# First layer of a feature-interaction network: the b tile replaced by a copy and a turned copy of y tile 0

## The edit

The b tile, its selection matrix, its matmul and its copy by ScalarE go. ScalarE copies y tile 0 into `ysame`; SyncE turns that copy by 16 partitions into `yrot` by two DMAs. The four products of the first layer are y0 with `yrot` and y2, y1, y3 with `ysame`; the squares of the 32 fields go through `raw16` and `p16`. The field turns and the weights are rearranged to match. The orders on TensorE, ScalarE, VectorE and GpSimd are new.

```diff
@@ weights
+L1_WITH = (None, 2, 1, 3)
@@ SyncE
+            def turn_y(c):
+                sp.wait_ge(s_ysame, c + 1)
+                sp.dma_start(yrot[0:P - TURN, :], ysame[TURN:P, :]).then_inc(s_yrot, 16)
+                sp.dma_start(yrot[P - TURN:P, :], ysame[0:TURN, :]).then_inc(s_yrot, 16)
...
+                    rotate(c, g % 2)
+                    if live(c + 1):
+                        turn_y(c + 1)
@@ GpSimd, an iteration
                 rest_by_pool(c, B)
...
+                rest_by_pool(c, Z)
...
                 rest_by_pool(c, X)
+                rest_by_pool(c, Y)
+                rest_by_dma(c, E)
...
-                rest_by_pool(c, Y)
-                rest_by_dma(c, E)
-                rest_by_pool(c, Z)
@@ TensorE, an iteration
-            if live(c - 2):
-                use_rest(c - 2, Z, last=True)
             if live(c - 1):
-                use_round(c - 1, X)
+                use_round(c - 1, Z)
...
             if live(c - 1):
-                use_round(c - 1, Y)
+                pe.wait_ge(s_whole, c)
+                nc.tensor.matmul(before, w2w[:, :], whole[:, YS, :], start=False, stop=False).then_inc(s_wused, 1)
                 use_rest(c - 1, A)
             if live(c + 1):
                 pe.wait_ge(s_stack, c + 2)
-                nc.tensor.matmul(misc[:, :], sel[:, YS, :], stack[:, 1 - parity, :],
-                                 start=True, stop=True).then_inc(s_bgen, 1)
                 if live(c - 1):
-                    pe.wait_ge(s_whole, c)
+                    pe.wait_ge(s_product[E], c)
                 make_y(1, 0)
             if live(c - 1):
                 use_round(c - 1, E)
                 use_round(c - 1, B)
+                dense_step()
+                use_rest(c - 1, Z)
+                use_round(c - 1, Y)
+                use_round(c - 1, X)
+                dense_step()
             if live(c):
...
                 use_round(c, A, first=True)
-            if live(c - 1):
-                pe.wait_ge(s_whole, c)
-                nc.tensor.matmul(before, w2w[:, :], whole[:, YS, :], start=False, stop=False).then_inc(s_wused, 1)
-                dense_step()
-                use_round(c - 1, Z)
-                use_rest(c - 1, Y)
-                use_rest(c - 1, B)
-                dense_step()
             if live(c + 1):
                 pe.wait_ge(s_p16, c + 2)
                 nc.tensor.matmul(misc[:, :], w16[:, :], p16[:, :], start=True, stop=False)
+            if live(c - 1):
+                use_rest(c - 1, B)
+            if live(c + 1):
...
                 make_y(1, 1)
...
                 make_y(1, 2)
+            if live(c - 1):
+                use_rest(c - 1, X)
+            if live(c + 1):
                 use_l1(0)
...
                 make_y(1, 3)
-            if live(c - 1):
-                use_rest(c - 1, X)
-            if live(c + 1):
-                for j in range(1, YS):
-                    use_l1(j)
+                for n in range(1, YS):
+                    use_l1(n)
             if live(c - 1):
                 use_rest(c - 1, E)
+                use_rest(c - 1, Y, last=True)
@@ ScalarE, an iteration (x, the rounding of E, and the stack's copy stay ahead)
             if live(c - 2):
-                act.wait_ge(s_used[Z], c - 1)
+                act.wait_ge(s_used[Y], c - 1)
...
             if live(c + 1):
-                act.wait_ge(s_bgen, c + 2)
-                nc.scalar.copy(bsb[:, 1 - parity, :], misc[:, :]).then_inc(s_b, 1)
-            if live(c):
-                round_part(c, A)
-            if live(c + 1):
+                act.wait_ge(s_y, (c + 1) * YS + 1)
+                nc.scalar.copy(ysame[:, :], ytile(0, 1 - parity)).then_inc(s_ysame, 1)
                 act.wait_ge(s_raw16, c + 2)
                 for to in (again16, high16):
                     nc.scalar.copy(p16[to, :], raw16).then_inc(s_high16, 1)
             if live(c):
+                round_part(c, A)
                 round_part(c, B)
+            if live(c):
+                round_part(c, X)
+                round_part(c, Y)
+                round_part(c, Z)
...
-            if live(c):
-                round_part(c, Z)
-                round_part(c, Y)
-                round_part(c, X)
@@ VectorE, an iteration (z1 stays first)
-            if live(c - 1):
-                if not live(c) and past(c - 1):
-                    dve.wait_ge(s_wused, c - 1)
-                nc.vector.tensor_tensor(whole[:, YS, :], ytile(0, 1 - parity), xr[:, 1 - parity, 0, :], ALU.mult).then_inc(s_whole, 1)
-            if live(c):
-                dve.wait_ge(s_x, 2 * c + 2)
-                product(c, A, parity)
             if live(c - 2):
...
                     nc.vector.tensor_tensor(z2[:, :], sum2, z2[:, :], ALU.add).then_inc(s_z2, 1)
+            if live(c):
+                dve.wait_ge(s_x, 2 * c + 2)
+                product(c, A, parity)
             if live(c + 1):
-                dve.wait_ge(s_b, c + 2)
-                make_l1(0)
-                nc.vector.tensor_tensor(raw16, ytile(0, 1 - parity)[EXTRA_Y, :], bsb[EXTRA_B, 1 - parity, :], ALU.mult)\
-                  .then_inc(s_raw16, 1)
+                dve.wait_ge(s_ysame, c + 2)
+                nc.vector.tensor_tensor(raw16, ytile(0, 1 - parity)[0:FIELDS, :], ysame[0:FIELDS, :], ALU.mult).then_inc(s_raw16, 1)
...
-                for k in (X, Y, Z):
-                    product(c, k, parity)
-            if live(c + 1):
-                for j in range(1, YS):
-                    make_l1(j)
-            if live(c):
+                product(c, X, parity)
+            if live(c + 1):
+                make_l1(0)
+            if live(c):
+                product(c, Y, parity)
+                product(c, Z, parity)
+            if live(c + 1):
+                for n in range(1, YS):
+                    make_l1(n)
+            if live(c):
+                if not live(c + 1):
+                    dve.wait_ge(s_wused, c)
+                nc.vector.tensor_tensor(whole[:, YS, :], ytile(0, parity), xr[:, parity, 0, :], ALU.mult).then_inc(s_whole, 1)
                 product(c, E, parity)
```

More of the change, by code:

```diff
@@ L35 @@
 TURN = 16
-Y_TURN = (((0, 7), (0, 6), (1, 5), (1, 15)), ((1, 8), (0, 12), (0, 15), (1, 3)),
[3 rows of a table removed]
-B_TURN = ((0, 6), (1, 3), (0, 15), (1, 0), (0, 12), (1, 13), (0, 0), (1, 14))
-EXTRAS = 24
-EXTRA_Y, EXTRA_B = slice(0, EXTRAS), slice(32, 32 + EXTRAS)
+Y_TURN = (((0, 10), (0, 9), (0, 2), (0, 5)), ((1, 3), (0, 11), (1, 9), (0, 6)),
[3 rows of a table added]
+L1_WITH = (None, 2, 1, 3)
 GROUP_YX = (((1, 2, 3), (0,)), ((1, 2, 3), (1,)), ((1,), (2, 3)), ((2,), (2, 3)), ((3,), (2, 3)), ((0,), (1, 2, 3)))
@@ L126, in dlrm_tower @@
         identb = sb("identb", [P, P], BF16)
-        sel = sb("sel", [PARTS * FIELDS, YS + 1, P], BF16)
+        sel = sb("sel", [PARTS * FIELDS, YS, P], BF16)
         w1t = sb("w1t", [P, YS + 1, CIN])
         w16 = sb("w16", [P, CIN], F32R)
+        second = sb("second", [FIELDS, 1])
         w2h = sb("w2h", [P, SPLITS, CIN], F32R)
@@ L135, in dlrm_tower @@
         stack = sb("stack", [PARTS * FIELDS, 2, N], BF16)
-        again16, low16, high16 = (slice(at, at + EXTRAS) for at in (32, 64, 96))
+        again16, low16, high16 = (slice(at, at + FIELDS) for at in (32, 64, 96))
         p16 = sb("p16", [P, N], F32R)
-        bsb = sb("bsb", [P, 2, N])
+        ysame = sb("ysame", [P, N])
+        yrot = sb("yrot", [P, N])
         xr = sb("xr", [P, 2, XS, N])
@@ L155, in dlrm_tower @@
         ysb = land[0:1, :, :].rearrange("p f d -> p (f d)")[:, 0:NB]
-        h1, h2 = whole, bsb
+        h1 = whole
+        h2 = land.rearrange("p f d -> p (f d)")[:, NB:NB + MT2 * N].rearrange("p (k n) -> p k n", n=N)
         def flat(tiles):
@@ L163, in dlrm_tower @@
         head_rest = [raw[:, i, :].rearrange("p (f d) -> p f d", f=FIELDS) for i in range(2)]
-        sel32 = flat(raw[0:PARTS * FIELDS, 2:4, :])[:, 0:(YS + 1) * P].rearrange("p (j n) -> p j n", n=P)
+        sel32 = flat(raw[0:PARTS * FIELDS, 2:4, :])[:, 0:YS * P].rearrange("p (j n) -> p j n", n=P)
         ybank = ctx.enter_context(nc.psum_tensor("ybank", [P, YS + 1, N], F32))
@@ L206, in dlrm_tower @@
         s_stack = sem("s_stack")
-        s_bgen = sem("s_bgen")
-        s_b = sem("s_b")
+        s_ysame = sem("s_ysame")
+        s_yrot = sem("s_yrot")
         s_y = sem("s_y")
@@ L269, in move @@
                 sp.dma_start(emb[:, :, :], land[:, :, :]).then_inc(s_emb, 16)
[L271 to L275, removed]
-                for g in range(PER_TILE):
-                    rotate(t * PER_TILE + g, g % 2)
-                    if g == MOVE_AT:
+            turn_y(0)
+            for t in range(TILES):
+                for g in range(PER_TILE):
+                    c = t * PER_TILE + g
+                    rotate(c, g % 2)
+                    if live(c + 1):
+                        turn_y(c + 1)
+                    if g == MOVE_AT and t < TILES - 1:
                         move(t + 1)
```

(76 more changed lines are left out.)

## What the kernel has to compute

```python
e = jnp.stack([tbl_f[ids[:, f]] for f in range(32)], axis=1)       # 1024 x 32 x 64
x1 = relu(einsum('bhd,bmd,ohm->bod', e, e, W1) + b1)               # 128 rows out
nxt, direct1 = x1[:, :64], x1[:, 64:]
direct2 = relu(einsum('bhd,bmd,ohm->bod', nxt, e, W2) + b2)        # 128 rows out
z = sum(concat([direct1, direct2], axis=1), axis=-1)               # 1024 x 192
y = mlp(concat([z, dense_ctx], axis=1))                            # 208 -> 512 -> 256 -> 1
```

## The kernel as it stood

| | |
|---|---|
| median of 3 runs (lowest to highest) | 2203.86 us (2203.41 to 2206.22) |
| profiled execution, its own time | 2205.06 us |
| span in the profile | 2203.3 us |
| granted TensorE clock, mean | 0.998 |
| TensorE (PE) busy | 2137.9 us, 97% |
| VectorE (DVE) busy | 1888.2 us, 86% |
| GpSimd (POOL) busy | 1875.6 us, 85% |
| ScalarE (ACT) busy | 1586.0 us, 72% |

### One profiled run, no edit

How to read it: one execution, slowest core, us unless ns; L and a number is a source line. 1 busy time by engine, 2 the same in 40 slices (tenths; PEclk the granted TensorE clock), 3 DMA queues, 4 the chain that set the end, 5 groups by cost and what they waited for, 6 DMA issues and landing times.

```text
span 2203.3 us, 24806 instructions
## 1 busy us (share of the span) xinstructions
PE 2137.9 (97%) x8428; PEld 1436.0 (65%) x8428; DVE 1888.2 (86%) x1950; ACT 1586.0 (72%) x1816; POOL 1875.6 (85%) x1052
## 2 busy tenths in 40 slices
PE   0999999999999999999999999999999999999999
PEld 0566666666666666666666666666666666666665
DVE  2889899889998899888898889988898888998882
ACT  1776777777776777767777777777777778777663
POOL 7888898898998899888898889889898887777772
PEclk9999999999999999999999999999999999999999
DMA  3667767677666776677766686677776676666662
GB/s 80 161 148 168 182 150 154 144 187 168 150 150 151 181 169 150 148 164 167 165 151 147 167 189 143 150 155 175 169 160 145 149 184 162 146 142 144 151 140 55
DMA packets 113200, 339.33 MB, mean 154 GB/s; under 512 B 22641, under 2 KB 23409, under 8 KB 110130
## 3 DMA queue, kind: packets, MB, share of 16 engines
q0 software_dynamic: 47360, 226.53, 51.4%
q1 hardware_dynamic: 65714, 111.22, 15.7%
HBM read 11.56 MB, written 0.00 MB: 5 GB/s over the span
## 4 chain that ended last, share of the span: by engine, by line
PE 95%; POOL 1%; DMA 1%; DVE 1%; issue 1%; ACT 1%; SPq 0%
PE misc L405 20%; PE acc L414 20%; PE acc L422 20%; PE acc L415 20%; PE ybank L400 5%; PE acc L480 5%; POOL emb L289 1%; PE misc L466 1%; PE misc L488 1%; PE misc L458 1%; PE ybank L380 1%; DMA xr<-xr 1%; DVE raw L643 1%; PE misc L380 0%; ACT xr L563 0%
## 5 line engine op out<-in xcount | busy, mean ns | idle before, releaser
L313 POOL TENSOR_TENSOR low<-raw,high 128x1024 fp32r<-128x1024 f32 (+1 forms) x512 | 1424.2, 2785 | 149.1 <-PE acc L422 114.9
L558 ACT CAST high<-raw 128x1024 fp32r<-128x1024 f32 (+1 forms) x512 | 565.4, 1152 | 311.9 <-DVE raw L643 307.1
L643 DVE TENSOR_TENSOR raw<-ybank,xr 128x1024 f32<-128x1024 f32 (+1 forms) x512 | 671.9, 1353 | 21.1 <-DMA xr<-xr 9.5
L414 PE MATMUL acc<-high,w2h 128*128 128x512 f32 x1152 | 516.4, 448 | 0.0
L405 PE MATMUL misc<-whole,w1t 128*128 128x512 f32 x1024 | 484.0, 595 | 0.0
L643 DVE TENSOR_TENSOR sums<-ybank,xr 128x1536 f32<-128x1536 f32 x256 | 447.4, 1748 | 9.5 <-DMA minus<-sums 8.3
L415 PE MATMUL acc<-high,w2l 128*128 128x512 f32 x1152 | 454.3, 394 | 0.0
L556 ACT ACTIVATE minus<-sums 128x1536 fp32r<-128x1536 f32 x256 | 381.4, 1490 | 3.6 <-PE acc L422 0.5
L647 DVE TENSOR_TENSOR whole<-ybank,bsb 128x512 f32<-128x512 f32 x512 | 328.7, 683 | 54.3 <-ACT bsb L576 51.4
L422 PE MATMUL acc<-low,w2h 128*128 128x512 f32 x1152 | 354.9, 416 | 0.0
L307 POOL DMA_DIRECT2D minus<-sums x256 | 281.8, 1101 | 77.7 <-PE acc L415 66.4
(11 more groups left out here) (75 smaller groups left out, 1852.5 us busy)
## 6 DMA issues: line engine op xcount, KB each, us to landing
minus<-sums POOLq DMA_DIRECT2D x256, 768.0 KB, 6.8
xr<-xr SPq DMA_DIRECT2D x128, 224.0 KB
xr<-xr SPq DMA_DIRECT2D x128, 192.0 KB
xr<-xr SPq DMA_DIRECT2D x128, 160.0 KB, 2.5
emb<-neg POOLq DMA_DIRECT2D x16, 1024.0 KB, 6.8
xr<-xr SPq DMA_DIRECT2D x128, 96.0 KB, 2.4
xr<-xr SPq DMA_DIRECT2D x128, 64.0 KB
emb<-land SPq DMA_DIRECT2D x7, 1024.0 KB, 4.6
```

The lines of the kernel that those rows point to most:

```text
L313: nc.gpsimd.tensor_tensor(rest_of(k), product_of(k), round_of(k).bitcast(F32), ALU.subtract)\
L414: nc.tensor.matmul(psum, weights[:, w, :], round_of(k)[:, i, :], start=first and i == 0, stop=False)
L558: nc.scalar.copy(round_of(k), product_of(k)).then_inc(s_round[k], 1)
L643: nc.vector.tensor_tensor(product_of(k), y, x, ALU.mult).then_inc(s_product[k], 1)
```

## Expected

The prediction took a new loop through z2 of 16.9 us, 0.4 us above TensorE's chunk, to bound the kernel: 128 x 0.4 = 51 us more, about 2256 us. A few us for A's rounding made 2260 us, range 2176 to 2286.

## Measured

The edit cost 6.7% of the run time.

| | before | after |
|---|---|---|
| median (lowest to highest) | 2204.03 us (2203.41 to 2206.22) | 2351.86 us (2345.35 to 2364.4) |
| ratio, 95% interval | | 1.0672 (1.0642 to 1.0701) |
| profiled execution | 2205.06 us | 2355.85 us |
| TensorE busy | 97% | 92% |
| VectorE / GpSimd / ScalarE busy | 86 / 85 / 72% | 78 / 79 / 68% |

What follows compares the result with a forecast made beforehand.

Steps and rivals of the forecast that it cites:

- Direction: Whole kernel: slower by over 0.2% was given 0.67, within 0.2% 0.05, faster by over 0.2% 0.28.
- TensorE set the pace before: On TensorE, 17 multiplications that make b in a window of 280 us gave a chunk of 16.5 us.
- the matmul for b was worth 0.23 us a chunk: On TensorE, the next instruction follows 0.23 us behind b's multiplication, which the change removes.
- The forecast saving of 29 us: On TensorE, removing b's multiplication would save 128 x 0.23 = 29 us if nothing else moved.
- The new loop: From z2 through product A, the first layer and ScalarE's Relu back to z2: 16.9 us, 0.4 us above the chunk.
- The few us that were added for the later rounding of A: A's rounding, now behind the two copies for p16, can hold TensorE a little longer: a few us added.
- replace work of like size and have time: The copies, the squares and the turn by DMA were taken to replace similar work; no time was added.
- The rival that the loop fits below TensorE: ScalarE reaches the Relu about 0.7 us earlier, loop below TensorE's 16.3 us: about 2178 us; faster was given 0.28.

## Review

### Why the prediction had the direction right and the size wrong

**Main cause of the outcome.** Take a chunk as the time between two starts of TensorE's multiplication of `p16`, a plain chunk as the median of these, and a late chunk as one that takes longer. Of the 146 us by which the stretch from the first chunk to the last grew, 50 us is a longer plain chunk (16.39 to 16.78 us, 127 times), and 97 us is late chunks. The plain chunk is longer because the addition to z2 now stands ahead of product A on VectorE: with that alone put back it is 16.18 us. The chunks are late because VectorE and ScalarE wait for DMAs that come late: the move of the next tile's embeddings behind late gathers, the turns of x beside the adding DMAs of 1 MB, and the new turn of y. With the bulk DMAs (the move and the adds) cut to an eighth the late part fell from 100 to 41 us and the kernel took 2301.3 us. Without the turn of y it took 2322.2 us. With z2 put back behind product A it took 2307.3 us. With all three taken away it took 2232.5 us, against 2351.9 us with none and 2204.0 us before. Within these late chunks TensorE's clock fell to its lower level for 3.4 us at a time; by an estimate at most 26 us of the loss is that (about 61 us at that level in the run, 10 us before).

- **Direction: right.** Slower was forecast at 0.67, and the ratio is 1.0672 (1.0642 to 1.0701). The forecast of 2260 us and its upper end of 2286 us were too low.
- **TensorE set the pace before, and the matmul for b was worth 0.23 us a chunk: right.** With z2 put back behind A the plain chunk of the changed kernel is 16.18 us, 0.21 us under the 16.39 of before. The forecast saving of 29 us is 27 us by this.
- **The new loop: right in mechanism and size.** z2 waits for ScalarE's Relu, A and all the products wait for z2, and x waits for the first layer's products; 16.9 us was forecast and 16.78 us is measured. That the increase of 0.4 us fits so closely is partly luck: the forecast took 16.5 us for the chunk of before, from 17 multiplications in 280 us, where the median is 16.39, and the two errors of 0.1 us cancel. Put into the kernel before alone, the same order gave 17.21 us and 2306.6 us. The few us that were added for the later rounding of A do not show by themselves: TensorE waits for it (45.1 us, 116 times), but with z2 put back and that rounding left late the plain chunk was 16.18 us.
- **The step that failed: that the copies, the squares and the turn by DMA "replace work of like size and have time".** Only the average chunk was summed, and nothing was put down for DMAs that land late. The turn adds two DMAs to six on the queue that carries the turns of x, 20480 packets in the run; VectorE waits for the turned y itself 19.3 us, and leaving the turn out gave back 30 us. And the changed orders on GpSimd and ScalarE were not followed through the chunks in which the next tile is fetched. The gathers now stand at the end of GpSimd's iteration, so the move waits 49.5 us for them (4.5 before); the negations stand at the end of ScalarE's iteration, right ahead of x, and wait 29.0 us for the move (9.0 before). VectorE waits 28.0 us for the turned x (9.5 before). Nothing was allowed for this where 97 us was due.
- **The rival that the loop fits below TensorE, at 2178 us: wrong.** VectorE waits for the Relu at z2 by 333.2 us in all, 120 times, and the plain chunk is above the one before.
- **What putting single orders back showed.** ScalarE's copies and negations alone made it slower (2371.3 us). With z2 behind A, the gathers alone took the negation's wait for the move from 35.9 to 1.3 us but left the time as it was (2304.1 us against 2307.3), as other chunks grew; gathers and copies together gave 2275.1 us. Taking A earlier on TensorE and ScalarE on top of that gave 2278.5 us, no gain: GpSimd's wait ahead of A's DMA fell by 207 us, and 194 us of waiting came up at its other work.
- **What stays open.** With all three causes away, 57 us of late chunks are left; 29 us is one chunk a tile in which ScalarE waits for the move, which starts only when the gathers have landed. That the gathers end late is read from the waits (SyncE's queue waits 58.4 us for them there) and was not taken away in that kernel. How much of the bulk DMAs' cost comes from their later place and how much from the traffic of the turns is not settled: the orders were not all put back at once. In the kernel before, adds of 1 MB and long issues stand beside the turns too, and VectorE waits for the turned x up to 1.6 us, but the chunks do not become late.

### What to carry to other kernels

When an order changes in a pipelined kernel, close each loop through the engines by the rows of one iteration, but then walk the iterations that differ (the next tile's fetch, the bulk DMAs) as well: here the plain chunk was forecast to about 0.1 us and two thirds of the loss lay in single late chunks, most of it in three of each sixteen. An instruction that waits for a DMA costs little ahead of work that has slack, as the negation did ahead of the roundings in the kernel before, and much where what follows has none: in the changed kernel it made chunks late ahead of x, and more so when it was put back ahead of the roundings (2371.3 us). Lay the starts of one instruction per iteration side by side for every run: the median and the sum of what exceeds it separate a longer loop from late iterations at once.

### What the runs showed of the hardware that was not expected

- Small DMAs between partitions can be held by a bulk add on another queue: beside an add of 1 MB four turns of x landed in 5.6 to 7.1 us, where the medians of the run are 2.4 to 2.6, and beside an eighth of it, in the same chunk, in at most 5.2 us. The waits for the turned x in a whole run were 28.0 us and 1.9 us. The issues on SyncE lengthen beside both, from 0.6 to 1.8 us and to 2.1 us, so the length of an issue does not tell how late its data land.
- Short waits of TensorE can cost twice: after waits of 0.84 and 1.34 us its granted clock was 0.50, the lower level, over the next 3 us, and two matmuls of the first layer took 1.69 us instead of 0.86. Twelve late chunks of the changed kernel hold such a stretch of 3.4 us each.
- A shorter loop does not give back its full gain while single chunks are held by DMAs: making the plain chunk 0.60 us shorter, 76 us over the run, gave only 45 us, as the held chunks kept their length.
- A wait can move instead of going away: GpSimd's wait ahead of A's DMA fell from 272.5 to 65.7 us, another of its waits rose from 0.9 to 195.2 us, and the time went from 2275.1 to 2278.5 us, within the spread of the runs.
